# Transposed attention scores on 32-row tiles of TensorE, four heads side by side, and one addition for the queries

**Profile.** How to read it: one execution, slowest core, us unless ns; L and a number is a source line. 1 busy time by engine, 2 the same in 40 slices (tenths; PEclk the granted TensorE clock), 3 DMA queues, 4 the chain that set the end, 5 groups by cost and what they waited for, 6 DMA issues and landing times.

```text
span 2641.1 us, 124602 instructions
## 1 busy us (share of the span) xinstructions
PE 2365.2 (90%) x49272; PEld 1680.8 (64%) x49272; DVE 1922.5 (73%) x15711; ACT 1222.3 (46%) x6979; POOL 288.8 (11%) x527
## 2 busy tenths in 40 slices
PE   4777788889999899999999989999999999999898
PEld 2444466666666666666666666666767676777666
DVE  4777767777777777777777778777887777778333
ACT  1333334444444444444454555555555555555222
POOL 3455430000000000000000000000000000000110
PEclk8999989999999999999999999999999999999899
DMA  4111110000100010100101011111111111111111
GB/s 153 61 49 51 55 50 23 20 25 22 33 29 26 24 32 32 33 30 29 40 31 37 32 39 34 40 36 36 43 41 39 43 41 46 41 44 40 60 67 61
DMA packets 79161, 110.07 MB, mean 42 GB/s; under 512 B 8718, under 2 KB 45966, under 8 KB 78195
## 3 DMA queue, kind: packets, MB, share of 16 engines
q1 hardware_dynamic: 78580, 102.11, 11.5%
HBM read 21.07 MB, written 15.47 MB: 14 GB/s over the span
## 4 chain that ended last, share of the span: by engine, by line
PE 69%; DVE 24%; issue 4%; ACT 2%; DMA 1%; POOL 0%; SPq 0%; DVEq 0%; POOLq 0%
PE gates_ps L479 39%; DVE gates_t L1032 11%; PE scores_ps L520 11%; DVE products L1038 6%; PE misc_ps L633 2%; PE scores_ps L508 2%; DVE q_head L1125 2%; PE pv_ps L536 2%; DVE mx L1024 2%; ACT tanh_c L881 2%; PE misc_ps L634 1%; PE misc_ps L651 1%; PE misc_ps L694 1%; DVE h_ring L1056 1%; PE scores_ps L511 1%
## 5 line engine op out<-in xcount | busy, mean ns | idle before, releaser
L874 ACT ACTIVATE gates<-gates_t 128x6 f32<-128x6 f32 (+1 forms) x4096 | 696.1, 205 | 1118.0 <-DVE gates_t L1032 1117.6
L479 PE MATMUL gates_ps<-Wh,h_ring 128*2 128x128 f32 x32768 | 1091.1, 273 | 27.8 <-DVE h_ring L1056 27.4
L1032 DVE STREAM_TRANSPOSE gates_t<-gates_ps 128x96 f32<-128x96 f32 (+1 forms) x4096 | 772.2, 226 | 428.8 <-PE gates_ps L479 424.2
L479 PEld LDWEIGHTS gates_ps<-Wh,h_ring 128*2 128x2 f32 x32768 | 739.2, 84 | 170.7 <-DVE h_ring L1056 58.1
L1038 DVE CUSTOM_DVE_ANT_1 products<-gates 128x4 f32<-128x4 f32 x4096 | 518.3, 163 | 18.5
L881 ACT ACTIVATE tanh_c<-gates 128x2 f32<-128x2 f32 x2048 | 418.6, 204 | 114.8 <-DVE gates L1038 52.9
L479 PE MATMUL gates_ps<-xp_st,pick_rows 128*2 128x128 bf16 x8200 | 290.8, 218 | 192.1 <-DVE gates_t L1032 161.0
L1056 DVE SCALAR_TENSOR_TENSOR h_ring<-gates,tanh_c 128x2 f32<-128x2 f32 x2048 | 359.3, 176 | 119.5 <-ACT tanh_c L881 17.0
L520 PE MATMUL scores_ps<-q_head,kst 128*128 128x128 f32 x2304 | 358.5, 293 | 17.9 <-DVE q_head L1125 16.5
L479 PEld LDWEIGHTS gates_ps<-xp_st,pick_rows 128*2 128x2 bf16 x8200 | 125.3, 79 | 373.1 <-DVE gates_t L1032 170.1
L520 PEld LDWEIGHTS scores_ps<-q_head,kst 128*128 128x128 f32 x2304 | 292.3, 193 | 96.0 <-issue 59.0
(11 more groups left out here) (141 smaller groups left out, 1780.2 us busy)
## 6 DMA issues: line engine op xcount, KB each, us to landing
wst<-Wqk SPq DMA_DIRECT2D x65, 256.0 KB, 2.4
gate_inputs<-xp_parts SPq DMA_DIRECT2D x51, 256.0 KB
xp_st<-gate_inputs SPq DMA_DIRECT2D x130, 96.0 KB, 2.0
x1st<-x SPq DMA_DIRECT2D x64, 128.0 KB, 2.2
kst<-kv_all SPq DMA_DIRECT2D x24, 256.0 KB, 2.3
vst<-kv_all SPq DMA_DIRECT2D x8, 512.0 KB, 2.9
kv_all<-kst SPq DMA_DIRECT2D x56, 64.0 KB, 1.8
vst<-kv_all SPq DMA_DIRECT2D x8, 448.0 KB, 3.1
```

The lines of the kernel that those rows point to most:

```text
L479: last = mm(gp[b][LANES * j:LANES * j + BATCH, 0:HALF], lhsT, rhs[:, lo:lo + HALF], start=start, stop=stop, skip_group_check=True, tile_po ...
L874: nc.scalar.activation(G[b][:, now, :, lo:hi].rearrange("p r g -> p g r"), Tsb[b][:, :].rearrange("p (g r) -> p g r", g=GATES)[:, lo:hi, 0 ...
L1032: v.transpose(Tsb[b][:, cols], gp[b][:, cols]).then_inc(done[b], 1)
```

**Old kernel.**

| what | value |
|---|---|
| time, median of 3 runs (lowest to highest) | 2644.52 us (2639.56 to 2648.9) |
| the profiled execution: its time, its span | 2642.88 us, 2641.1 us |
| TensorE matmuls, busy | 2365.2 us (90%) |
| VectorE, busy | 1922.5 us (73%) |
| ScalarE, busy | 1222.3 us (46%) |
| chain that ended last, by engine | TensorE 69%, VectorE 24% |
| exact scores (L520), TensorE busy, instructions | 358.5 us, 2304 |
| one mask product (L523) on its own, in the timeline | 0.22 us |
| one addition of 128x128 on VectorE (L1125 holds four of 32x128), OT product L1193 as the nearest of that shape | 0.29 us |
| from one tile's query additions to the next's in the last part | 22.67 us |

**Task.**

```python
def step(carry, xp_t):                      # 1024 of these, one after the other
    prev_h, prev_c = carry
    h_bar = xp_t + prev_h @ Wh              # (2, 1024)
    i, f, o = sigmoid(three quarters of h_bar); g = tanh(the last quarter)
    next_c = f * prev_c + i * g
    next_h = o * jnp.tanh(next_c)
    return ((next_h, next_c), next_h)
x = x + hs
scores = jnp.einsum('bhqd,bhkd->bhqk', q, k) / jnp.sqrt(jnp.float32(HDIM))
scores = jnp.where(causal, scores, MASK_OUT)
attn = jax.nn.softmax(scores, axis=-1)
out = jnp.einsum('bhqk,bhkd->bhqd', attn, v)
x = x + (out @ c_proj_w + c_proj_b)
```

**Change tried.**

`q_head`, with its zeros, gives way to `q_max`, in which the four heads' queries keep their own 32 partitions; it is made by one addition over 128 partitions where four over 32 were used. The exact scores contract over 32 rows, each head on its own row tile (`tile_position=(32 j, 0)`), and the four heads take turns, block by block. In the recurrence all four heads' first chunk (up to four key blocks) stands at step 10, where it stood one head a step at steps 10 to 13; the second chunk stands at step 14, where it stood at steps 14 and 15 and at 0 and 1 of the next body. The causal masks follow all the heads' products. Filler products (`keep_warm`, whose result nobody reads) are put at steps 11, 12 and 13, and at 0 and 1 also in the late phases. In the last part, heads go in pairs.

```diff
@@ -129,7 +129,7 @@
         q_r = sb("q_rounded", [P, BLOCK], F32R)
         k_r = sb("k_rounded", [P, SEQ], F32R)
 
-        q_head = sb("q_head", [P, QUADS, BLOCK])
+        q_max = sb("q_max", [P, BLOCK])
         mx = sb("mx", [P, QUADS, 3])
         MT = sb("MT", [P, P])
         PT = sb("PT", [P, QUADS, PHASES, BLOCK])
@@ -512,16 +512,20 @@
                               skip_group_check=True)
                 return last
 
-            def scores_t(c, j, total):
-
-
-                for kb in range(c, min(c + CHUNK, total)):
-                    o = S[j][:, (kb - c) * BLOCK:(kb - c + 1) * BLOCK]
-                    last = mm(o, kst[:, kb * BLOCK:(kb + 1) * BLOCK], q_head[:, j, :], start=True,
-                              stop=kb != total - 1, skip_group_check=True)
-                    if kb == total - 1:
-                        last = mm(o, identh[:, :], tri_th[:, :], start=False, stop=True, skip_group_check=True)
-                last.then_inc(p2_ready[c // CHUNK], 1)
+            def scores_t(c, heads, total):
+
+                end = min(c + CHUNK, total)
+                for kb in range(c, end):
+                    at = slice((kb - c) * BLOCK, (kb - c + 1) * BLOCK)
+                    for j in heads:
+                        last = mm(S[j][:, at], kst[quad(j), kb * BLOCK:(kb + 1) * BLOCK], q_max[quad(j), :], start=True,
+                                  stop=kb != total - 1, skip_group_check=True, tile_position=(LANES * j, 0))
+                        if kb == end - 1 and end != total:
+                            last.then_inc(p2_ready[c // CHUNK], 1)
+                if end == total:
+                    for j in heads:
+                        mm(S[j][:, at], identh[:, :], tri_th[:, :], start=False, stop=True,
+                           skip_group_check=True).then_inc(p2_ready[c // CHUNK], 1)
 
             def image_scores_t():
 
@@ -576,8 +580,8 @@
                 def fillers(st):
 
                     if B > CHUNK:
-                        return 0
-                    return int(st in (0, 1, 8, 9, 14, 15) or (B == 1 and st in (10, 11, 12, 13)))
+                        return int(st in (0, 1, 11, 12, 13))
+                    return int(st in (0, 1, 8, 9, 11, 12, 13, 14, 15) or (B == 1 and st == 10))
 
                 def keep_warm():
 
@@ -604,10 +608,6 @@
                             last = mm(PV[0:QUADS, tile * P:(tile + 1) * P], VIMG_T[:, (st - 7) * TILES + tile, :],
                                       ident[:, :], start=True, stop=True, skip_group_check=True)
                         last.then_inc(img_mm, 1)
-                    if st in (0, 1) and old and Bold > CHUNK:
-
-                        pe.wait_ge(exp_done[0], QUADS * (T - 1) + 2 + st + 1)
-                        scores_t(CHUNK, 2 + st, Bold)
                     if ph == 0:
 
                         i, k = divmod(st, KT)
@@ -679,10 +679,9 @@
                         open_misc("max")
                         pe.wait_ge(mt_done, T + 1)
                         nc.tensor.transpose(misc[:, 0:P], MT[:, :], ident[:, :]).then_inc(misc_ready, 1)
-                    if new and st in (10, 11, 12, 13):
-                        if st == 10:
-                            pe.wait_ge(misc_free, misc_use(ph, n, new, old, "max") + 1)
-                        scores_t(0, st - 10, B)
+                    if new and st == 10:
+                        pe.wait_ge(misc_free, misc_use(ph, n, new, old, "max") + 1)
+                        scores_t(0, range(QUADS), B)
                     if st == 10 and old:
                         open_misc("sel")
                         pe.wait_ge(oT_ready, T)
@@ -695,9 +694,9 @@
                     if st == 15 and new:
                         open_misc("img2")
                         image_scores_t()
-                    if new and st in (14, 15) and B > CHUNK:
-                        pe.wait_ge(exp_done[0], QUADS * T + st - 14 + 1)
-                        scores_t(CHUNK, st - 14, B)
+                    if new and st == 14 and B > CHUNK:
+                        pe.wait_ge(exp_done[0], QUADS * (T + 1))
+                        scores_t(CHUNK, range(QUADS), B)
                     for _ in range(fillers(st) if lstm and new else 0):
                         keep_warm()
 
@@ -764,17 +763,17 @@
                 if not lead(n):
                     queries_in = last_use(n - 1, "max") + 1
 
-                def p2(c, j):
+                def p2(c, heads):
                     if c == 0:
-                        pe.wait_ge(exp_done[1], QUADS * (late - 1) + j + 1)
-                        if j == 0:
+                        pe.wait_ge(exp_done[1], QUADS * (late - 1) + heads[-1] + 1)
+                        if heads[0] == 0:
                             pe.wait_ge(kst_half_in[0], 16 * (n + 1))
                             pe.wait_ge(misc_free, queries_in)
                     else:
-                        pe.wait_ge(exp_done[0], QUADS * T + j + 1)
-                        if j == 0:
+                        pe.wait_ge(exp_done[0], QUADS * T + heads[-1] + 1)
+                        if heads[0] == 0:
                             pe.wait_ge(kst_half_in[1], 16 * (n + 1))
-                    scores_t(c * CHUNK, j, PHASES)
+                    scores_t(c * CHUNK, heads, PHASES)
 
                 def output_product(name, tile, count):
 
@@ -799,34 +798,26 @@
                     for_max(6, 7)
                     maxima_to_rows()
                     return
-                p2(0, 0)
+                p2(0, (0, 1))
                 open_misc("img2")
                 image_scores_t()
-                p2(0, 1)
                 if start:
                     project("q", 0)
-                p2(0, 2)
+                p2(0, (2, 3))
                 if before:
                     output_product("proj", n - 1, T)
                 if start:
                     project("k", 1)
-                p2(0, 3)
-                if start:
                     image_scores()
                     for_max(0, 1)
-                p2(1, 0)
+                p2(1, (0, 1))
                 if start:
                     for_max(2)
                     own_values()
-                p2(1, 1)
+                    for_max(3, 4)
+                p2(1, (2, 3))
                 if start:
-                    for_max(3, 4)
-                p2(1, 2)
-                if start:
-                    for_max(5)
-                p2(1, 3)
-                if start:
-                    for_max(6)
+                    for_max(5, 6)
                 pe.wait_ge(vimg_ready, T + 1)
                 pe.wait_ge(misc_free, last_use(n, "img2") + 1)
                 mm(PV[:, 0:BLOCK], vimg_st[:, :], PTi[:, :], start=True, stop=False,
@@ -1001,7 +992,6 @@
             v.tensor_copy(pick[:, :], pickf[:, :])
             for k in range(KT):
                 v.tensor_scalar(ring[:, STEPS - 1, k, :], condT[:, k, :], 2.0, None, ALU.mult).then_inc(h_done[k], 1)
-            v.memset(q_head[:, :, :], 0.0)
             v.memset(MT[:, :], 0.0).then_inc(ready, 1)
             dve.wait_ge(loaded, 16 * len(REST))
             v.tensor_copy(identh[:, :], ident[:, :])
@@ -1120,10 +1110,7 @@
                                         negate=True).then_inc(mt_done, 1)
                     if st == 9 and new:
                         dve.wait_ge(misc_ready, misc_use(ph, n, new, old, "max") + 1)
-                        for j in range(QUADS):
-                            rows = slice(LANES * j, LANES * (j + 1))
-                            last = v.tensor_tensor(q_head[rows, j, :], qT[rows, :], misc[rows, 0:BLOCK], ALU.add)
-                        last.then_inc(misc_free, 1)
+                        v.tensor_tensor(q_max[:, :], qT[:, :], misc[:, 0:BLOCK], ALU.add).then_inc(misc_free, 1)
                     if st == 10 and old:
                         dve.wait_ge(misc_ready, misc_use(ph, n, new, old, "sel") + 1)
                         v.reciprocal(rec[:, 0:BLOCK // 2], misc[:, 0:BLOCK // 2])
```

**Forecast.** It took the VectorE and ScalarE chain to bound recurrence steps at about 2.2 us, and TensorE's order to bound the last part. 2644.5 - 35 (last part) + 3 (recurrence) gave about 2612 us, between 2588 and 2655.

**Outcome.** The kernel now needs 1.2% more time.

The changed kernel is slower: 2676.3 us median (2671.75 to 2678.74), beside 2643.41 us of the kernel before (2639.56 to 2648.9); the ratio is 1.0121, with a 95% interval of 1.0102 to 1.0141. That is some 33 us, or 1.2%. The profiled execution took 2671.75 us, with a span of 2670.0 us, 28.9 us more than that of before.

What follows compares the result with a forecast made beforehand.

Steps and rivals of the forecast that it cites:

- The step that failed: Last part: a tile's eight head-chunks of 1.16 us, in pairs, take four times that; about 35 us less over eight tiles.
- row tiles give four heads in the time of one: Exact scores: four heads on row tiles take one head's time, as rounded scores suggest, 0.50 us for two, 0.49 for one.
- The way forecast as the strongest to end slower: 128-column loads or float32 passes go one after another; steps 10 and 14 grow by about 0.9 us; total about 2695 us.
- The saving forecast for a tile: Last part, per tile: pairs save some 4 us, one addition saves 0.9 us, some of it turning into waits.
- the recurrence comes out near even: Recurrence over 56 bodies: between 5 us less and 12 us more.
- the sum: Whole kernel: 2644.5 - 35 + 3, about 2612 us, the 3 us being for the recurrence.
- some 2.5 was forecast: Recurrence, step 10, late phases: one addition ends TensorE's 0.29 us wait, bringing 2.77 us to some 2.5 us.
- steps 11 to 13 stayed at their 2.2 us: Recurrence: VectorE and ScalarE set a floor of about 2.2 us a step, so taking scores out there frees nothing.
- The masks in a row: Recurrence: four masks in a row, at step 10 early and step 14 late, were allowed 0.2 to 0.5 us.

**Why the prediction was wrong.**

The forecast was 2612 us, between 2588 and 2655, and the kernel took 2676.3 us.

- The main cause of the slowdown is TensorE's clock in the last part, the eight tiles that follow the recurrence. The step that failed is the one that priced a pair of heads there (the exact scores of two heads side by side on 32-row tiles) at the full-clock length of one head's scores, 1.16 us, and summed a saving of 35 us over eight tiles. It took the clock as given. With the exact scores on 32 of 128 rows the granted clock of a tile was 0.50 to 0.71 where it had been 0.92 to 1.00 in most tiles, so that the other products of the tile became up to 1.8 times as long too: one product with the values, of 32 instructions, took 1.9 us for 1.08. The stretch from the recurrence's last maxima to the end went from 210.95 to 242.81 us.
- The trace of before held a sign of it. In the very tile from which the 1.16 us were read, the head before that took 2.08 us, and three of the seven stretches of before, from one tile's addition to the next's, had a mean clock of 0.92:

```profile
2538.14 2.08 PE L520 MATMUL scores_ps<-q_head,kst 128*128 128x128 f32 x8
```

- That it is the row tiles and not the order: with heads one at a time in the old order, but on 32-row tiles and with one addition, the clock stayed at 0.50, a tile took 34.5 us and the kernel 2735.0 us. With the old last part behind the new recurrence it took 2639.6 us, 0.38% less than before, the clock back at 0.85 to 1.00. The one addition was not tried alone, but tiles with it and with twenty 128-row products added, whose result nobody reads, ran at a clock of 1.00.
- That row tiles give four heads in the time of one was right: 1.17 us for four heads, 1.16 us for one. The way forecast as the strongest to end slower, that loads or passes follow one another, did not come about; the kernel was slower by another way, which the prediction did not name. (That way's price, about 2695 us, is some 2700 us when its terms are added: 2644.5 + 3 + 70, less half of 35.)
- The saving forecast for a tile, 4 us by the pairs and 0.9 us by the single addition, less some waits, shows at full clock: a tile took 18.50 us with ten filler products (over 128 rows, read by nobody) in it, and 20.25 us with twenty, against 21.09 us before. One filler costs 0.175 us by these two, so without any, at full clock, a tile would be about 16.7 us, near the 4.4 us a tile that the 35 us stand for; that is an estimate, and no run had that clock without fillers.
- That the recurrence comes out near even (5 us less to 12 us more) came true at the edge of its range, 4.7 us less where the sum took 3 us more, and in part by luck. The four additions' 1.17 us became 0.29, and step 10 went from 2.77 to 2.61 us in a late body, where some 2.5 was forecast; steps 11 to 13 stayed at their 2.2 us, as forecast. But over the three late phases step 14, which now holds all heads' second chunk and the masks, grew by 0.46 to 0.56 us on average, and step 3 became 0.29 to 0.74 us shorter, for which the prediction had no term. By phase it was 2.1, 2.0, 2.6 and 3.2 us less in the first, second, fourth and fifth, 0.2 more in the third, and 4.4 and 0.7 us more in the sixth and seventh; why step 3 became shorter wasn't tried.
- The masks in a row were allowed 0.2 to 0.5 us; four of them take 0.40 us together, one on its own 0.22.

What the engine did before the clock rose can be read from two timelines. Before the change, at the start of the last part, which both kernels enter at half clock:

```profile
2470.18 2.05 PE L520 MATMUL scores_ps<-q_head,kst 128*128 128x128 f32 x8 [1.36 <-DVE q_head L1171]
...
2473.10 2.08 PE L520 MATMUL scores_ps<-q_head,kst 128*128 128x128 f32 x8
...
2476.38 1.16 PE L520 MATMUL scores_ps<-q_head,kst 128*128 128x128 f32 x8
```

Two heads' scores over 128 rows at half clock, 2.05 and 2.08 us, and the third runs at full. After the change no such stream stands there. At the end of the second tile the clock rose for some microseconds behind the products with the values, which use all 128 rows: the first pair took 1.16 us. It fell again behind that pair, and the second ran at half clock:

```profile
2518.90 1.89 PE L540 MATMUL pv_ps<-PT,vst 128*32 128x128 f32 x32
...
2523.92 1.16 PE L731 MATMUL misc_ps<-x,wst 128*128 128x128 f32 x4 [0.36 <-ACT PTi L948]
...
2525.40 1.70 PE L521 MATMUL scores_ps<-q_max,kst 32*128 32x128 f32 x14
```

In the recurrence the row tiles did no such harm: there the products with Wh over 128 rows stand in every step, and the clock was 1.00 from 2427 to 2443 us. That those products, and the fillers which the change put into some steps, are what held it there was not tried.

Open: which share of 128-row work keeps the clock. Ten fillers held it once it had risen, in all but one of the later tiles of the trace, but the first two tiles had a mean of 0.50 and 0.57; a burst at the start of the last part alone wasn't tried.

**What to carry to other kernels.**

Before products are packed into row tiles, look at what holds TensorE's clock in that stretch: if those products are most of its 128-row work, price the stretch at the half clock too, with everything else that runs in it. Here one stage with other 128-row products in every step took the packing, four heads at a time, and kept its clock, while another lost it and took 15% longer (242.81 us for 210.95). A busy share near 100% says nothing against this; read the granted clock stage by stage.

**What the runs showed of the hardware that was not expected.**

- A last part with its float32 scores on 32 of 128 rows, one head at a time, left the granted clock at 0.50 for whole tiles of 34.5 us with TensorE busy 97% of them, while the same number of instructions, with the scores over 128 rows, had 1.00 at a busy share of 90%.
- Four row tiles of 32x128 in float32 ran side by side almost without loss: 1.17 us for 32 instructions, 1.16 us for 8 on the full array.
- Ten added products of 128 rows that nobody reads made a tile shorter than it was without them: 18.5 us at a clock of 1.00, for 28.5 us at 0.50. The kernel as a whole, at 2640.28 us, came out no quicker than with the old last part behind the same recurrence, 2639.61 us.
